# Banded position-bias products in three column strips, a new order of stack transfers, and a hold on later stacks

**Profile.** The page is one execution under the profiler, slowest core; times in us unless marked ns, Lnnn a source line. Parts: engine busy times, 40 slices in busy tenths (PEclk is TensorE's granted clock), DMA queues, the critical chain, the costliest instruction groups (busy, mean ns, idle before and its releaser), DMA issues.

```text
span 1028.5 us, 12134 instructions
## 1 busy us (share of the span) xinstructions
PE 924.0 (90%) x3889; PEld 522.5 (51%) x3889; DVE 649.3 (63%) x1281; ACT 415.8 (40%) x789; POOL 116.7 (11%) x101
## 2 busy tenths in 40 slices
PE   5875889999999879999899888999999997999958
PEld 2534444544666535544656645554655754455425
DVE  4756678883742778885561768887472468788221
ACT  2110236765220326767221134767322034677420
POOL 7022100000220300000220300000022110000000
PEclk9988889999999999999999998999999999999979
DMA  8100287712100177740220058760220037770020
GB/s 273 45 0 1 46 113 88 84 45 83 64 19 1 34 103 97 86 77 4 83 82 1 0 99 105 84 107 3 83 82 1 0 62 111 88 85 11 2 82 21
DMA packets 42827, 63.03 MB, mean 61 GB/s; under 512 B 9704, under 2 KB 28936, under 8 KB 42760
## 3 DMA queue, kind: packets, MB, share of 16 engines
q1 hardware_dynamic: 40992, 61.64, 34.2%
q10 hardware_dynamic: 1416, 0.53, 0.2%
q0 software_dynamic: 352, 0.01, 0.0%
HBM read 25.99 MB, written 2.10 MB: 27 GB/s over the span
## 4 chain that ended last, share of the span: by engine, by line
PE 52%; issue 27%; DVE 7%; DMA 5%; POOL 4%; SPq 3%; ACT 2%; POOLq 0%; DVEq 0%; ACTq 0%
PE PS L1054 22%; PE PS L1207 9%; PE PS L1247 8%; PE PS L1223 8%; DMA QS<-max_rows 3%; SPq L425 2%; POOL rstd L506 2%; PE PS L1320 2%; DVE nat L784 1%; DMA WO<-in_L_xattn_wo 1%; DMA KS<-k_parts 1%; PE PS L1301 1%; DVE neg_max L935 1%; ACT PROB L693 1%; DVE stats L763 1%
## 5 line engine op out<-in xcount | busy, mean ns | idle before, releaser
L935 DVE TENSOR_REDUCE neg_max<-PS 128x1 f32<-128x512 f32 x512 | 323.8, 681 | 65.6 <-PE PS L1207 62.2
L693 ACT ACTIVATE PROB<-PS 128x512 f32<-128x512 f32 x512 | 270.8, 601 | 124.3 <-PE PS L1223 123.2
L1207 PE MATMUL PS<-KS,QS 96*128 96x512 f32 x384 | 177.6, 479 | 21.1 <-DMA QS<-max_rows 9.4
L1223 PE MATMUL PS<-QS,KS 98*128 98x512 f32 x384 | 156.2, 413 | 0.8 <-ACT PROB L693 0.8
L1247 PE MATMUL PS<-PROB,V 128*17 128x512 f32 x1024 | 133.9, 598 | 6.5 <-DMA QS<-max_rows 6.5
L1207 PEld LDWEIGHTS PS<-KS,QS 96*128 96x128 f32 x384 | 75.0, 198 | 112.4 <-DVE neg_max L935 69.1
L506 POOL TENSOR_TENSOR rstd<-var_eps,minus_half 128x2 f32<-128x2 f32 (+1 forms) x40 | 33.5, 839 | 718.8 <-DVE var_eps L773 718.8
L1223 PEld LDWEIGHTS PS<-QS,KS 98*128 98x128 f32 x384 | 74.9, 197 | 20.5 <-ACT PROB L693 8.8
L588 ACT ACTIVATE geluT<-PS 128x512 f32<-128x512 f32 x32 | 19.1, 597 | 128.0 <-PE PS L1054 128.0
L1054 PE MATMUL PS<-actT,W 128*128 128x512 f32 x128 | 58.6, 618 | 1.1 <-ACT actT L625 1.1
L1054 PE MATMUL PS<-W,hT 128*128 128x256 f32 x256 | 56.2, 380 | 3.7 <-DVE hT L885 3.7
(11 more groups left out here) (155 smaller groups left out, 1178.7 us busy)
## 6 DMA issues: line engine op xcount, KB each, us to landing
W<-in_L_xattn_w SPq DMA_DIRECT2D x8, 1024.0 KB, 7.5
QS<-q_parts SPq DMA_DIRECT2D x64, 128.0 KB, 4.7
KS<-k_parts SPq DMA_DIRECT2D x64, 128.0 KB, 4.9
QS<-q_parts SPq DMA_DIRECT2D x64, 64.0 KB, 2.3
KS<-k_parts SPq DMA_DIRECT2D x64, 64.0 KB, 2.3
QS_lent<-q_parts SPq DMA_DIRECT2D x32, 128.0 KB, 4.6
KS_lent<-k_parts SPq DMA_DIRECT2D x32, 128.0 KB, 4.9
x_in<-in_x SPq DMA_DIRECT2D x4, 512.0 KB, 3.6
```

The lines of the kernel that those rows point to most:

```text
L693: act.activation(PROB[:, blk % 2, s % NJ, half, :], PS[:, SCORE_BANK + u % SCORE_BANKS, :], ACT.Exp, scale=KD ** -0.5).then_inc(exped.sem, 1)
L935: nc.vector.tensor_reduce(neg_max[:, g % 2, c:c + 1], PS[:, n % MAX_BANKS, :], AX.X, ALU.max, negate=True).then_inc(max_red.sem, 1)
L1207: pe.matmul(PS[:, n % MAX_BANKS, :], QS[slot][0:ROW_MAX, j, t * P:(t + 1) * P], KS[slot][0:ROW_MAX, j, :], start=True, stop=True).then_inc ...
L1223: pe.matmul(PS[:, SCORE_BANK + u % SCORE_BANKS, :], KS[slot][0:ROWS, j, st * P:(st + 1) * P], QS[slot][0:ROWS, j, :], start=True, stop=Tru ...
```

**Starting point.**

- time, median of 3 (lowest to highest): 1033.01 us (1031.96 to 1035.9)
- profiled execution: its time, its span: 1030.19 us, 1028.5 us
- TensorE busy (matmul): 924.0 us, 90% of the span
- VectorE busy: 649.3 us, 63%
- ScalarE busy: 415.8 us, 40%
- GpSimd busy: 116.7 us, 11%
- chain that ended last: PE 52%, issue 27%, DVE 7%, DMA 5%, POOL 4%, SPq 3%

**Task.**

```python
# first block, the part that the strips compute
mask = (jnp.abs(idx[:, None] - idx[None, :]) < 64)
w = pos_bias * mask                       # zero outside the band
ek = jnp.exp(k - max_k)
ew = jnp.exp(w - max_w)                   # outside the band: exp(-max_w[t]) for every j
num = jnp.einsum('tj,bjd->btd', ew, ek * v)
den = jnp.einsum('tj,bjd->btd', ew, ek)
y = jax.nn.sigmoid(q) * num / den         # then y @ wo, layernorm, MLP, layernorm
...
# second block: M = 2 attentions of 16 heads with 16 features each
scores = jnp.einsum('mbhtk,mbhsk->mbhts', q, kk) / jnp.sqrt(16.)
attn = jax.nn.softmax(scores, axis=-1)
ctx = jnp.einsum('mbhts,mbhsk->mbthk', attn, v)
...
# then layernorm, a softmax over 8 experts, the best 2 applied with a gelu, weighted and added
```

**Patch.** It does four things. The products for `den` and `num` are made in three strips of columns (0 to 192, 192 to 320, 320 to 512): in each strip two source tiles meet the band and are multiplied one by one, and the other two, whose weights are the same for every source row, are added first on GpSimd and multiplied once. GpSimd makes these sums (6 additions of 128 x 256 in a batch) ahead of its additions for the residuals. SyncE issues the stack transfers of round 0's groups 2 and 3 in a new order with those of round 1, and holds the second half of round 2 and all behind it until the maxima rows of round 0 have landed; VectorE copies the maxima rows of round 0 one step earlier. TensorE's expert matmuls are placed differently among the products of the next batch: all four hidden tiles ahead of the output projection, three of the four output tiles ahead of the transposes.

```diff
@@ -38,6 +38,9 @@
 NF = F // P
 EPS_XATTN, EPS_FFN = 1e-5, 1e-6
 QUAD = 32
+
+STRIPS = ((0, 192, (0, 1), (2, 3)), (192, 320, (1, 2), (0, 3)), (320, 512, (2, 3), (0, 1)))
+assert all(hi <= k * P - BAND + 1 or lo >= (k + 1) * P + BAND - 1 for lo, hi, _, far in STRIPS for k in far)
 
 
 ROW_PARTS = 32
@@ -181,6 +184,8 @@
         ekT = at("ekT", ra + 8192, [P, ND, T])
         EK = at("EK", ra + 12288, [P, NT, D])
         EKV = at("EKV", ra + 16384, [P, NT, D])
+        EK_far = at("EK_far", ra, [P, len(STRIPS), D])
+        EKV_far = at("EKV_far", ra + 8192, [P, len(STRIPS), D])
         den = at("den", ra + 20480, [P, ND, T])
         x_in = at("x_in", ra + 24576, [P, NT, D])
         z_in = at("z_in", ra + 28672, [P, NT, D])
@@ -278,6 +283,8 @@
         ek_turned = count("ek_turned", 2)
         ek_copied = count("ek_copied", 2)
         ekv_made = count("ekv_made", 2)
+        ek_far_made = count("ek_far_made", len(STRIPS))
+        ekv_far_made = count("ekv_far_made", len(STRIPS))
         den_done = count("den_done", ND)
         num_done = count("num_done", ND)
         den_copied = count("den_copied", ND)
@@ -428,14 +435,17 @@
                     sp.wait_ge(qk_lo.sem, qk_lo.at(b, 2 * j + 2))
                     sp.wait_ge(qk_hi.sem, qk_hi.at(b, 2 * j + 2))
                     stack_tiles(0, slice(j, j + 1))
-                    if j > 0:
-                        stack_tiles(1, slice(j - 1, j))
-                stack_tiles(1, slice(NJ - 1, NJ))
+                    if j == 2:
+                        stack_tiles(1, slice(0, 1))
+                for j in range(1, NJ):
+                    stack_tiles(1, slice(j, j + 1))
                 for r in range(2, HT):
                     if r >= RING:
 
                         sp.wait_ge(scored.sem, scored.at(b, 2 * PER_ROUND * (r + 1 - RING)))
                     for tiles in HALF_TILES:
+                        if r == 2 and tiles.start > 0:
+                            sp.wait_ge(max_stacked[0].sem, max_stacked[0].at(b, 16))
                         stack_tiles(r, tiles)
                 if after is not None:
 
@@ -508,6 +518,16 @@
             def wide(v):
                 return v[:, :].rearrange("p (a d) -> p a d", a=1).broadcast_to([P, NT, D])
 
+            def far_sums(b):
+
+                pool.wait_ge(v_done.sem, v_done.at(b, 2))
+                pool.wait_ge(ek_copied.sem, ek_copied.at(b, 2))
+                for f, (_, _, _, (i, j)) in enumerate(STRIPS):
+                    nc.gpsimd.tensor_tensor(EK_far[:, f, :], EK[:, i, :], EK[:, j, :], ALU.add).then_inc(ek_far_made.sem, 1)
+                pool.wait_ge(ekv_made.sem, ekv_made.at(b, 2))
+                for f, (_, _, _, (i, j)) in enumerate(STRIPS):
+                    nc.gpsimd.tensor_tensor(EKV_far[:, f, :], EKV[:, i, :], EKV[:, j, :], ALU.add).then_inc(ekv_far_made.sem, 1)
+
             def residuals(b, before):
 
                 if before is not None:
@@ -544,6 +564,7 @@
                     roots(after, 0)
                 roots(b, 4)
                 if after is not None:
+                    far_sums(after)
                     residuals(after, b)
 
             pool.wait_ge(exponent_made, 1)
@@ -567,6 +588,7 @@
             pool.wait_ge(rows_made, 3)
             pool.wait_ge(x_loaded.sem, x_loaded.at(0, 16))
             residuals(0, None)
+            far_sums(0)
             batch_row(0, 1)
             with pool.Fori(1, B - 1) as b:
                 batch_row(b, b + 1)
@@ -941,7 +963,7 @@
                 for s in range(-LEAD, LAST_STEP + 1):
                     m = s + LEAD
                     g, i = m // PER_ROUND, m % PER_ROUND
-                    if i == 1 and 1 <= g <= HT:
+                    if i == (0 if g == 1 else 1) and 1 <= g <= HT:
                         dve.wait_ge(max_turned.sem, max_turned.at(b, g))
                         if g >= 3:
                             q = (g - 3) % 2
@@ -1124,18 +1146,25 @@
 
             def batch_row(b, before, after):
 
+                def weighted(bank, near, far, far_made, i):
+
+                    for f, (lo, hi, (k, l), (m, _)) in enumerate(STRIPS):
+                        pe.matmul(PS[:, bank, lo:hi], near[:, k, i * P:(i + 1) * P], EWT[:, k, lo:hi], start=True, stop=False)
+                        pe.matmul(PS[:, bank, lo:hi], near[:, l, i * P:(i + 1) * P], EWT[:, l, lo:hi], start=False, stop=False)
+                        pe.wait_ge(far_made.sem, far_made.at(b, f + 1))
+                        a = pe.matmul(PS[:, bank, lo:hi], far[:, f, i * P:(i + 1) * P], EWT[:, m, lo:hi], start=False, stop=True)
+                    return a
+
                 pe.wait_ge(ek_copied.sem, ek_copied.at(b, 2))
                 for i in range(ND):
-                    product(PS[:, i, :], lambda k: EK[:, k, i * P:(i + 1) * P], lambda k: EWT[:, k, :],
-                            NT).then_inc(den_done.sem, 1)
+                    weighted(i, EK, EK_far, ek_far_made, i).then_inc(den_done.sem, 1)
                     if i == 0 and before is not None:
                         route_experts(before)
                 pe.wait_ge(ekv_made.sem, ekv_made.at(b, 2))
                 for i in range(ND):
-                    product(PS[:, 2 + i, :], lambda k: EKV[:, k, i * P:(i + 1) * P], lambda k: EWT[:, k, :],
-                            NT).then_inc(num_done.sem, 1)
+                    weighted(2 + i, EKV, EKV_far, ekv_far_made, i).then_inc(num_done.sem, 1)
                 if before is not None:
-                    expert_hidden(before, 0, range(2))
+                    expert_hidden(before, 0, range(NF))
 
                 pe.wait_ge(y_made.sem, y_made.at(b, ND))
                 for t in range(NT):
@@ -1143,10 +1172,10 @@
                     if t % 2:
                         a.then_inc(attn_done.sem, 1)
                 if before is not None:
-                    expert_hidden(before, 0, range(2, NF))
+                    expert_product(before, 0, range(NT - 1))
                 turn(b, 4, nat, (z_made, 1), turned)
                 if before is not None:
-                    expert_product(before, 0, range(NT))
+                    expert_product(before, 0, range(NT - 1, NT))
                 pe.wait_ge(actT_made.sem, actT_made.at(b, 1))
                 pe.wait_ge(mlp_loaded.sem, mlp_loaded.at(b, 2 * 16))
                 for i in range(NH):
```

**After the run.** New time over old: 0.9746, so faster.

The changed kernel takes 1005.28 us (median of 4, 1003.58 to 1008.89); the kernel before, beside it, 1032.7 us. The ratio is 0.9746, with a 95% interval of 0.9717 to 0.9774: faster by 2.5%. The profiled execution's span fell from 1028.5 to 1004.2 us, by 24.3 us.

The account below looks back on a forecast made before the run. The prediction took TensorE to bound the kernel, with holes where each batch's attention starts. 18 us there and 6 us from the first blocks sum to 24 us, a time of 1009; allowing for the queues, 1011 us, range 1001 to 1023.

Parts of the forecast that it names:

- 2 of them given back: Whole kernel: the terms sum to 24 us, a time of 1009; for what the queues give back, 1011 us was said.
- the start of attention: Ahead of each batch's second pass: new order, earlier copy and hold win about 4.5 us in each of four batches, 18 us.
- the first blocks: Banded products and moved expert matmuls: 2 us in each of three batches, nothing in the first, 6 us.
- The wait for round 0's last stack: TensorE's 1.98 us wait, second batch: four round 1 transfers, about 0.6 us each, go behind round 0's last group, 2.5 us earlier.
- The forecast's three terms: Start of attention, per batch: stack order 2.5 us, earlier copy about 1.3 us, hold perhaps 1 us; given as about 4.5 us.
- The hold: SyncE's queue before the second pass: takes transfers out of the way of the maxima rows, perhaps 1 us.
- The early copy: Maxima rows of round 0, ahead of the second pass: the earlier copy saves one step, about 1.3 us.
- The strips: Banded products: strips of 192 and 128 columns take 0.16 and 0.13 us, a product 2.7 us against 3.5.
- the forecast's way to a slower kernel: Nine weight loads bind strips at 0.22 us, 4.0 us a product; held stacks come late to round 2; 1042 us, slower 0.04.
- the three shorter products: Banded products: the first of four is hidden by a wait for the expert choice; three win some 2.2 us a batch.
- the moved expert matmuls: TensorE in the first block: they fill the waits that remain; no size of their own given.
- GpSimd's sums: Additions for the banded products, about 0.6 us each: finish before `num` starts and are mostly off the path.

**Why the prediction was right, and where it was not.**

**The main cause.** 24 us were forecast as a sum, 2 of them given back, and 1011 us as the time; 1005.28 us was measured, 27.4 less than the 1032.7 of the kernel before and within the range, and the profiled span fell by 24.3 us. The cause of most of it is that the second attention pass of each batch starts sooner: the stage from the first maxima matmul to the first matmul of that pass takes 20.8 to 20.9 us in every batch, where it was 24.8 to 26.6, 19.15 us in all. The order of the stack transfers decides most of this. With that order alone put back the kernel took 1020.91 us, 0.991 of the time before, where the whole change makes 0.9746, and the stage was back at 24.1 to 24.8 us. With only the start of attention changed (order, hold, early copy) the kernel took 1017.88 us, 13.7 less than before, though TensorE was busy nearly as long (920.5 us against 924.0). The two large terms came out near their forecasts: 19.15 us for the start of attention where 18 were forecast, 6.34 for the first blocks where 6 were. That the total came so near is in part luck: the second passes took 5.0 us longer where 2 were set aside, 3.8 us were won outside the stages that the forecast named, and both large terms rest on steps that worked otherwise than it said.

**The wait for round 0's last stack** was forecast to shrink by 2.5 us in a batch, by four transfers of 0.6 us. The end of round 0's maxima in the second batch moved from 17.40 to 15.09 us after the first maxima matmul, 2.3 us: right. With the copy, 1.2 us sooner, and 1.3 us less from the rows' issue to the second pass this makes the second batch's 4.8 us. The forecast's three terms (2.5, 1.3 and 1) add to 4.8 as well, though it wrote 4.5; what the last two are worth, and why, is told next.

**The hold was credited with the faster landing of the maxima rows, about 1 us in a batch. That step failed.** The queue stood at most 0.13 us at the hold in any batch, and without it the stage took the same 20.7 to 20.9 us (the kernel took 1007.85 us, the changed one 1005.28, with intervals that overlap). What sped the rows up is when they are issued against round 2's first 128 KB transfers. In the kernel before they were issued 2.9 us after round 2's first transfer (at 20.45 and 17.60 us of the second batch's stage), in the changed one 1.58 us before. By the semaphore updates in the traces the rows landed 4.2 to 4.8 us after their issue in the kernel before, 2.4 to 3.0 us in the changed one, 2.2 to 2.6 us without the hold and 4.6 to 5.5 us with the old order, hold and all. With the copy one step later they took 2.3 us when issued 0.10 and 0.18 us ahead of round 2's first transfer, 3.2 us when 0.27 us behind it and 5.5 us when 0.56 us behind. Those are about the times that the stack transfers themselves take to land (median, last number of the line), 128 KB from round 2 on and 64 KB in rounds 0 and 1:

```profile
QS<-q_parts SPq DMA_DIRECT2D x64, 128.0 KB, 4.7
...
QS<-q_parts SPq DMA_DIRECT2D x64, 64.0 KB, 2.3
```

The Trainium skill, DMA: Bandwidth & Descriptors, section Queues, rings and completion order, says that a transfer's semaphore increment lands only after every earlier write of that DMA engine, across its queues. The numbers above agree with it, though no run here shows the order of writes inside an engine.

**The early copy was counted as one step, 1.3 us in each batch.** The copy did come 1.2 us sooner after the maxima (1.54 us instead of 2.75 in the second batch), but with the copy late again the stage of two batches was as short as before, 20.97 and 20.93 us; the first lost 3.2 us and the last 0.8. Its worth is to stay ahead of round 2's transfers, not to take a step off the path. With it the stage ends on the maxima pass itself: TensorE waits for no rows there (in the second batch they had landed 2.7 us after their issue, and the second pass began after 3.9).

**The second pass gave back more than was allowed for.** 2 us were set aside; the four passes took 5.00 us longer: 6.2 us more in the first two batches, 1.2 less in the last two. TensorE's waits for maxima rows of later rounds grew from 6.5 to 9.0 us. The granted clock explains 1.7 us in the first batch, but over all four passes it was the kernel before that lost more to it (told below), so the rest stays open. Nor is it shown that the earlier start costs this: with the first block alone changed, where the second pass starts as late as ever, the four passes took 408.9 us, 4.4 more than the 404.5 of before, and with everything changed but the copy 404.5.

**The strips.** The forecast of 0.16 and 0.13 us an instruction and 2.7 us a product held: 0.16, 0.11 and 5.25 / 2 = 2.6 us, against 3.5 before. That weight loads would bind them, the forecast's way to a slower kernel, did not happen. But the forecast let the three shorter products count on their own, 2.2 us in a batch (by its own figures 3 x 0.8 = 2.4), with the moved expert matmuls as an extra. It is the other way about: VectorE sets when `y` is there, so a shorter product only lengthens TensorE's wait for it. With the strips kept and the expert matmuls put back in their old places TensorE waited 4.05 us for `y` in the second batch, and the kernel took 1022.57 us. With the moves the waiting time holds two more hidden tiles, and the first block up to the MLP is 2.2 to 3.0 us shorter in the later three batches; strips and moves together, with the start of attention as before, took 1023.6 us, 8.0 less than before, where 6 were forecast. The first batch, counted at nothing, lost 1.56 us: it has no expert work to fill the wait, and TensorE waited 3.87 us for `y` there where it had waited 1.57.

**GpSimd's sums were called mostly off the path.** `y` comes later: the output projection starts 285.64 - 265.20 = 20.44 us after the first banded product in the second batch, where it was 19.24. The step that grew stands in the changed kernel's timeline:

```profile
271.70 2.37 POOL L539 TENSOR_TENSOR res<-emb,bo_row 128x1024 f32<-128x1024 f32 x1
...
272.40 1.68 DVE L855 TENSOR_TENSOR small<-top_p 128x1 f32<-128x1 f32 x1
```

In the kernel before, GpSimd's addition was over before VectorE's began:

```profile
270.49 2.36 POOL L519 TENSOR_TENSOR res<-emb,bo_row 128x1024 f32<-128x1024 f32 x1
...
275.70 0.14 DVE L833 TENSOR_TENSOR small<-top_p 128x1 f32<-128x1 f32 x1
```

VectorE's addition of one column, 0.14 us before, took 1.68 us and ended with GpSimd's addition, at 274.08 and 274.07; the sums push that addition under VectorE's choice of experts, on which `y` waits. The Trainium skill, SBUF — State Buffer, section SBUF: two separate sides, has it that a VectorE operation with two SBUF inputs and a GpSimd operation that reads SBUF exclude one another; the two ends agree with that. Of the way to `y` in the second batch this step is 1.54 us longer, the other steps ahead of it 0.3 us shorter in sum, and behind it both kernels need the same time within 0.1 us. That GpSimd's addition is what holds VectorE up was argued from the trace, not tried.

**What stays open.** The two halves of the change alone win 13.7 and 8.0 us, 21.8 together, and the whole 27.4; the intervals are about 5 and 2.5 us to either side, so it is not settled whether the halves help each other. The moved expert matmuls were not tried without the strips, so what they would win behind the longer products is not known.

**What to carry to other kernels.**

When a small transfer ends a wait, look at what other queues issue just before it: here a transfer of 16 KB took 5.5 us when issued 0.56 us behind the first of a row of 128 KB transfers, and 2.3 us when 0.10 us ahead of it. Order issues by who is needed first before adding a hold; the hold here found its condition met or nearly so (0.13 us at most) and did nothing for the wait that it was meant to shorten. Before an engine's work is shortened ahead of a wait, see which engine ends that wait, and have other work ready to fill it; shortened products that only reach the wait sooner bring nothing.

**What the hardware showed that was not expected.**

A wait of TensorE can cost more than its length. In the kernel with the strips but the expert matmuls in their old places, the window of the 4.05 us wait and the windows behind it (stretch, us, busy us of PE, PEld, DVE, ACT, POOL, granted clock, DMA share, GB/s):

```profile
282.50:286.50 4.00, 0.00 (x1) 0.00 (x1) 3.88 (x5) 0.58 (x1) 0.00 (x0) 1.00 0.00 0
286.50:291.70 5.20, 5.20 (x16) 4.26 (x17) 1.40 (x3) 0.00 (x0) 0.00 (x0) 0.67 0.00 0
291.70:296.00 4.30, 4.08 (x13) 1.83 (x12) 3.64 (x14) 1.22 (x3) 1.53 (x2) 1.00 0.00 2
```

Behind the wait the granted clock is 0.67 of full speed on average, so part of the stretch ran at 1.2 GHz in place of 2.4, and the 16 matmuls of the output projection took 5.41 us; in the changed kernel, behind a wait of 0.62 us, the same 16 took 3.72 at a clock of 1.00. The wait cost 1.7 us more than itself. The changed kernel meets this in its first batch, in the second pass: behind a wait of 2.52 us for maxima rows the granted clock is 0.77 from 150 to 165 us. From the second pass's start to 165 us it was 0.87 over 26.64 us, where the kernel before had 0.91 over 19.67 us: at full clock the same work would have been shorter by some 0.13 x 26.64 = 3.5 us and 0.09 x 19.67 = 1.8 us. The difference is part of the 4 us by which the first batch's second pass got longer.

Taken over all four second passes the clock went the other way. In the kernel before, each of them starts behind a wait of 2.0 to 2.6 us for the maxima rows, and its granted clock was 0.98, 0.98, 0.97 and 0.98 over the passes; in the changed kernel, whose passes start without that wait, it was 0.97, 0.98, 1.00 and 1.00. By these clocks and the passes' lengths the loss is, as an estimate, 8 to 9 us before and some 5 us now. In the second batch it was 0.67 over the 5.16 us behind that wait, and is 1.00 over the first 5.53 us of the pass now: there the wait that was taken away gave back clock as well as its own length.
